# Vision tower on eight cores: search thresholds kept in PSUM, row maxima negated by a reduce, image 0's turned maxima in a bank of the score blocks

### Which function is being tuned?

```python
weights = (jnp.einsum('bsd,do->bso', x, wr) + br)[..., 0]
k = max(1, int(CAPACITY * s))
kk = k - 1 if k > 1 else 1
_, idx = jax.lax.top_k(weights, k)
sel_idx = idx[:, :kk]
```

```python
scores = jnp.einsum('bhtd,bhsd->bhts', q, k) / jnp.sqrt(jnp.float32(HD))
scores = jnp.where(causal[None, None], scores, jnp.float32(-1e+30))
att = jax.nn.softmax(scores, axis=-1)
```

### Which lines change?

Three edits.

1. The two tiles `kept` become columns 16 to 23 and 32 to 39 of the PSUM bank whose first seven columns are `totals`. What was written to and read from `top_kept` in SBUF is now written to and read from PSUM.
2. -max is made by a TENSOR_REDUCE with `negate` over an axis of one element, in place of a TENSOR_SCALAR with -1.
3. In `before()` the score blocks of image 0 have five banks; the sixth, pair[1][:, 1, :], takes both turned thirds. PE issues the first turn four blocks later (`TURN_BEHIND`), without waiting for `v_ready`, and the second after the first was copied. DVE copies the first one two blocks later (`COPY_BEHIND`).

```diff
-        kept = [P.sb(c, f"top_kept{k}", [128, CANDS + 1], I32) for k in range(2)]
+        kept = [S[3][:, 1, 16 * k + 16:16 * k + 16 + CANDS + 1].bitcast(I32) for k in range(2)]
         totals = S[3][:, 1, 0:CANDS]
...
-            v.memset(kept[0][:], 0).then_inc(top, 1)
+            v.memset(kept[0], 0).then_inc(top, 1)
...
-                then(v.tensor_reduce(after[:, CANDS:CANDS + 1].bitcast(F32), now[:].bitcast(F32), axis=AX.X, op=ALU.max))
+                then(v.tensor_reduce(after[:, CANDS:CANDS + 1].bitcast(F32), now.bitcast(F32), axis=AX.X, op=ALU.max))
...
-        first_mp = [p[:, k, :] for p in (pair[2], pair[0], pair[1]) for k in range(2)]
+        first_mp = [pair[2][:, 0, :], pair[2][:, 1, :], pair[0][:, 0, :], pair[0][:, 1, :], pair[1][:, 0, :]]
+        first_turn = pair[1][:, 1, :]
...
+        TURN_BEHIND, COPY_BEHIND = 3, 2
...
-                for q in range(2):
-                    for n in range(DONE[q - 1] if q else 0, DONE[q]):
-                        top_unit(n, 0, 0, first_mp)
-                    if q == 0:
-                        pe.wait_ge(v_ready, BO)
-                    turn(av[q], 0, q)
+                for n in range(DONE[1]):
+                    top_unit(n, 0, 0, first_mp)
+                    if n == DONE[0] + TURN_BEHIND:
+                        turn(first_turn, 0, 0)
+                pe.wait_ge(nm_copied, 1)
+                turn(first_turn, 0, 1)
...
-                nc.vector.tensor_scalar(nmh[:], mT, -1.0, None, ALU.mult).then_inc(hi, 1)
+                nc.vector.tensor_reduce(nmh[:], mT.rearrange("p t (h z) -> p t h z", z=1), axis=AX.X, op=ALU.max, negate=True)\
+                    .then_inc(hi, 1)
...
-                for q in range(2):
-                    for n in range(DONE[q - 1] if q else 0, DONE[q]):
-                        reduce(n, 0, first_mp)
-                    join(0, q)
-                    copy_turned(av[q], 0, q)
+                for n in range(DONE[1]):
+                    reduce(n, 0, first_mp)
+                    if n == DONE[0] - 1:
+                        join(0, 0)
+                    elif n == DONE[0] - 1 + COPY_BEHIND:
+                        copy_turned(first_turn, 0, 0)
+                join(0, 1)
+                copy_turned(first_turn, 0, 1)
```

### Where does the old version spend its time?

The page is one execution under the profiler, slowest core; times in us unless marked ns, Lnnn a source line. Parts: engine busy times, 40 slices in busy tenths (PEclk is TensorE's granted clock), DMA queues, the critical chain, the costliest instruction groups (busy, mean ns, idle before and its releaser), DMA issues. The chain is left out here.

```text
span 770.4 us, 19515 instructions; the slowest of 8 cores (764.3 to 770.4 us)
## 1 busy us (share of the span) xinstructions
PE 681.7 (88%) x8180; PEld 368.5 (48%) x8180; DVE 513.8 (67%) x999; ACT 389.1 (51%) x671; POOL 144.1 (19%) x133
## 2 busy tenths in 40 slices
PE   6987979996999999799657999999889799999997
PEld 4653433444665556455333444444443344555553
DVE  2576676667855653566777888788745569676765
ACT  2544353243778877577642454544546453333342
POOL 0001445791000000006236111102114100000000
PEclk9998998997999999899766999999989999999999
DMA  7530000000006540232293030300000000000000
GB/s 210 149 104 1 2 1 2 1 2 1 3 13 170 133 116 24 61 133 54 54 142 57 2 64 1 63 2 2 2 1 1 1 2 3 16 2 16 2 16 15
DMA packets 17494, 31.62 MB, mean 41 GB/s; under 512 B 5662, under 2 KB 7840, under 8 KB 16896
## 3 DMA queue, kind: packets, MB, share of 16 engines
q1 hardware_dynamic: 16832, 29.33, 16.0%
q10 hardware_dynamic: 576, 1.05, 0.4%
HBM read 25.70 MB, written 3.55 MB: 38 GB/s over the span
## 5 line engine op out<-in xcount | busy, mean ns | idle before, releaser
L1748 ACT ACTIVATE prob<-pair 128x684 f32<-128x684 f32 (+5 forms) x144 | 82.2, 596 | 84.6 <-PE pair L1657 61.2
L1767 DVE TENSOR_REDUCE mx<-pair 114x1 f32<-114x456 f32 (+3 forms) x188 | 108.0, 606 | 24.4 <-PE pair L1606 12.1
L757 ACT ACTIVATE gelu_out<-pair,b 128x514 f32<-128x514 f32 x128 | 84.5, 689 | 56.6 <-PE pair L580 56.6
L2044 ACT ACTIVATE ex_sl<-pair 128x514 f32<-128x514 f32 x88 | 52.7, 599 | 93.0 <-PE pair L1946 88.2
L2094 DVE TENSOR_TENSOR ex_hu<-ex_sl,pair 128x514 f32<-128x514 f32 x88 | 60.8, 691 | 38.8 <-PE pair L1946 36.3
L1603 PE MATMUL pair<-k_stack,q_stack 96*114 96x456 bf16 (+3 forms) x240 | 76.3, 354 | 7.8 <-DVE mx L1767 6.8
L580 PE MATMUL pair<-XN,w 64*64 64x257 f32 x1024 | 81.6, 390 | 0.9 <-ACT gelu_out L757 0.9
L1946 PE MATMUL pair<-HN,ex_w 64*64 64x257 f32 x896 | 71.5, 393 | 0.9 <-ACT ex_sl L2044 0.4
L596 PE MATMUL pair<-gelu_out,w2c 64*64 64x257 f32 x896 | 67.9, 383 | 1.1 <-ACT gelu_out L757 0.9
L1654 PE MATMUL pair<-q_stack,k_stack 98*128 98x342 bf16 (+8 forms) x288 | 60.8, 284 | 7.7 <-DVE XO L1312 3.1
L1987 PE MATMUL pair<-ex_hu,ex_w 64*64 64x257 f32 x704 | 54.2, 379 | 4.0 <-DVE we L1287 3.4
(11 more groups left out here) (255 smaller groups left out, 1244.0 us busy)
## 6 DMA issues: line engine op xcount, KB each, us to landing
gelu_out<-in_patches SPq DMA_DIRECT2D x16, 393.5 KB
XO<-sel_rows SPq DMA_DIRECT2D x40, 128.5 KB, 3.9
silu_sel_hid<-sel_rows SPq DMA_DIRECT2D x24, 128.5 KB, 3.9
q_stack<-parts_d SPq DMA_DIRECT2D x24, 128.5 KB, 5.0
parts_d<-part SPq DMA_DIRECT2D x12, 192.8 KB, 8.1
ex_w<-in_ex_w SPq DMA_DIRECT2D x2, 704.0 KB, 5.0
XN<-XN SPq DMA_DIRECT2D x8, 128.5 KB, 2.4
out<-ex_out ACTq DMA_DIRECT2D x4, 257.0 KB, 3.0
```

What stands on the lines that cost most here:

```text
L757: nc.scalar.activation(gelu_out[:, x % 2, m, q, :, :], S[(4 * x + k) % 2][:, :, 0:CH], ACT.Gelu_apprx_tanh, bias=b1[:, m:m + 1]).then_inc( ...
L1748: nc.scalar.activation(prob[(u // 2) % 3][0:m, 2 * kv:2 * kv + 2, 0:w], ps[n % 2][0:m, :, 0:w], ACT.Exp, scale=0.25).then_inc(expd, 1)
L1767: nc.vector.tensor_reduce(out, places[(NU * x + n) % len(places)][0:TB, 0:nh * w].rearrange("p (h n) -> p h n", h=nh), axis=AX.X, op=ALU.m ...
L2044: nc.scalar.activation(sl[n % 2][:], place("g", n)[:, :, 0:CH], ACT.Silu).then_inc(silu_done, 1)
```

### How fast was the old version?

| what | us |
|---|---|
| median of 3 runs (775.53 to 777.39) | 776.4 |
| the profiled execution's own time | 772.54 |
| its span, slowest core | 770.4 |
| spans of the eight cores | 764.3 to 770.4 |
| PE busy | 681.7 (88%) |
| DVE busy | 513.8 (67%) |
| ACT busy | 389.1 (51%) |
| POOL busy | 144.1 (19%) |

### Faster or slower?

Faster: a run takes 1.6% less time than it did.

| | us |
|---|---|
| before, median of 4 runs (775.53 to 778.62) | 776.89 |
| the change, median of 4 runs (763.27 to 765.08) | 764.29 |
| ratio | 0.9836, 95% interval 0.9811 to 0.9861 |
| the profiled execution of the change, its own time | 763.27 |
| its span, slowest core (core 4; the cores 756.2 to 761.3) | 761.3 |

The change is 12.6 us faster (10.8 to 14.7 by the interval), where 10.2 was forecast. Executions in which a die ran at a lower granted clock are left out of all medians and ratios; that leaves one of e2 and none of e3 and e4, so the kernels are compared by their mean span too, which is that of all cores whose granted clock over the whole run was 0.93 or more, with its standard error, the cores taken as independent.

The account below looks back on a forecast made before the run. TensorE was taken to set the pace, with two holes, in the search and ahead of image 0. Gains of 9.6 + 0.6 = 10.2 us off the 776.4 us median gave 766.2 us, range 762.8 to 770.1.

Parts of the forecast that it names:

- Part 1: Search, kept in PSUM: GpSimd's hold and TensorE's 6.7 us wait go, plus 2.9 us of clock; 9.6 us gained.
- I take nothing: Search's digit chains: no cost taken for VectorE's added PSUM reads and writes; 2.4 us kept for the range.
- (b): Rival, search: the digit's chain grows through PSUM by up to the bound, 768.6 us; 9%.
- (d): Rival, search: results through PSUM between VectorE instructions are slow; at 0.4 us a step, 780.0 us; 2%.
- Part 2: Negation by TENSOR_REDUCE: no difference by itself; in the images it moves a wait by two instructions; nothing gained.
- I cost it at nothing: Negation in the images: the hold moves by two instructions, VectorE followed by TensorE at a distance; 0 us.
- Part 3: Image 0's turns: reduces done 4.6 us earlier, most lost to a new VectorE wait on GpSimd; 0.6 us gained.
- It gets in 0.14 us before 414.25: Second join of image 0: held SCALAR_TENSOR_TENSOR enters at 414.11, near GpSimd's chain end; turn at 414.33, 0.6 us gained.
- Rival (a): Image 0's second join: held instruction enters between two GpSimd instructions; 5.2 instead of 0.6 us, 761.6 in all; 8%.
- Rival (c): No hold by GpSimd; 7.15 us belong to the instruction form's first use; 0.6 us gained, 775.8 us; 4%.
- The clock behind the second hole: Ahead of image 0: the 0.50 granted clock from 415 to 421 stays; 1.5 us either way for the range.
- the clock's term: Search: without the hole no fall to the 0.50 granted clock is expected; another 2.9 us gained.

Follow-up runs that it names:

- e2: Kernel before with only image 0's turns, banks and copies changed, negation still a TENSOR_SCALAR: 773.05 us in one execution; mean span 765.81 against 765.80 us.
- e3: Kernel before with only the negation changed, to a TENSOR_REDUCE: mean span 766.20 ± 0.83 us against 765.69 ± 0.32.
- e4: Kernel before with the TENSOR_REDUCE negation and image 0's changed turns, kept left in SBUF: mean span 763.81 ± 0.60 us, 2.0 ± 0.7 less.
- e1: Kernel before with only the kept tiles moved to PSUM: 764.53 us, ratio 0.9892; mean span 8.1 us less.
- e5: Kernel before, kept in SBUF, with GpSimd pausing after 26 of its 32 additions until the search ended: 763.48 us, ratio 0.9884.
- e9: The change measured again, unaltered, on another chip (also e9_change): 762.19 us, ratio 0.9865 to before.
- e11: The change with the tile XO moved by two floats (8 bytes) in SBUF: 761.03 us, ratio 0.9864.
- e6: The change with two unread two-SBUF-operand TENSOR_TENSORs added, one in the search, one after image 0's 13th reduce: 772.58 us in one execution.
- e10: Kernel before, kept in SBUF, with the tile XN moved by two floats (8 bytes): 766.47 us, ratio 0.9928.

### Why was the prediction right or wrong?

**Part 1, right in mechanism and in place.** The wait of 6.7 us went and the clock of 0.50 with it, 9.69 us between the same two instructions against 9.6 forecast. But both figures rest on before's core 0, where the hole had cost the most: over the eight cores the search became 9.2 us shorter in the mean, so that the low clock had cost 2.5 us (9.2 less 6.7) and not 2.9. Over the whole kernel e1 shows 8.1 ± 0.6, and e5, which removes the same hole, 8.9 ± 0.6. Whether e1 falls short of 9.2 at all is open: it does so by less than twice its error.

**"I take nothing" for PSUM, right.** From the SCALAR_TENSOR_TENSOR of a count to the TENSOR_REDUCE behind it there are 0.27 us through PSUM against 0.26 through SBUF, and the counts stayed 4.12 us apart. Rivals (b) and (d) fall. By the rule of the Trainium skill (VectorE: DVE Perf Modes, TRN2 errata) that I weighed, a digit would have grown by 0.13 us, an estimate from that page; these rows don't show it for instructions of 8 elements.

**Part 2, "I cost it at nothing", missed.** The step was that it only moves the hold by two instructions. It does, but with part 3 in place this decides which seam is met. The TENSOR_SCALAR took the seam ahead of the fourth product for itself, the TENSOR_REDUCE leaves it to the join: 1.05 us of the turn, shown by e2 against the change.

**Part 3, the hold right, its end wrong.** The 4.6 us of the reduces came out at 4.61, and the hold took most of them, as forecast. The step that failed is "It gets in 0.14 us before 414.25": it gets in one seam earlier. The term was 0.6 and measured 1.6 us. The unused seams of the search had been taken for a rule for every chain of GpSimd (they were counted as six; with a seam every 1.24 us, 19.77 / 16, five lie between 169.66 and 176.79), and they were one of only two examples, of which the other had no seam in it. Rival (a) had the right kind of mechanism, at the wrong seam: it put the entry ahead of the first product of XO, 5.2 us, and three seams stayed shut there, as e9's core 4 shows. The "for the whole instruction" of the Trainium skill (SBUF — State Buffer, two separate sides) fits the seam that was used and not those that weren't.

**The clock behind the second hole, right:** still 0.50 from 408 to 414. No gain from it, and nothing lost: from the second turn to GpSimd's first instruction in the images it was 22.07 us (414.94 to 437.01) and is 22.11 (405.88 to 427.99). Before, then now:

```profile
437.01 0.91 POOL L1861 TENSOR_TENSOR lden<-two,lden 128x342 f32<-128x342 f32 x1 [20.09 <-DVE lden L1831]
427.99 0.91 POOL L1867 TENSOR_TENSOR lden<-two,lden 128x342 f32<-128x342 f32 x1 [18.57 <-DVE lden L1837]
```

**The sum.** 9.6 + 0.6 = 10.2 was forecast. The parts measured 8.1 (e1) and 2.0 (e4) in mean spans, the whole 11.1 ± 0.6 (e9), and the medians gave 12.6 and 10.4. The median of 764.29 lies 1.9 us below the 766.2 forecast. The mis-sized term of parts 2 and 3 makes 1.0 of this, and the clock's term, 0.4 too high in the mean, takes some of it back: that the sum came so close to the 10.4 of e9 is in part luck. The rest is within what the measurement leaves open.

**Rival (c), no hold by GpSimd,** fell with e5.

### What carries over to other kernels?

A short VectorE instruction that takes microseconds is to be held against GpSimd's timeline: if its end, less its usual length, lies 0.13 to 0.14 us ahead of one of GpSimd's ends, one operand in PSUM, an operation that isn't held or a pause of GpSimd frees VectorE, and a shorter row of GpSimd shortens the hold. How long a hold lasts has to be read at its own place, as a chain of GpSimd's instructions is neither one block nor a row of open seams. Where TensorE stands behind such a hold, look at the clock after it too, and on every core: here it cost 2.3 to 3.0 us behind a wait of 6.7, and behind one of 2.0 nothing on five cores and 1.6 us on three.

### What did the runs show of the hardware that I had not expected?

- **Which seams are open is not settled.** Used, on all cores of the change and of e2, e4, e9 and e11: the one between the third and fourth product of XO. Used in e6: the one behind the first addition to R. Passed: all of L817's, up to seven in a row, and those ahead of the first, second and third product (the first two of these on one core only, e9's core 4). The length of the next instruction does not decide it, nor did moving a tile by 8 bytes open or close a seam (e10, e11); other causes were not tried.
- **Start addresses set the length of GpSimd's two-tensor instructions.** Moving one operand by 8 bytes took 128x514 additions from 1285 to 1094 ns, 15%. In the products of XO the same shift changed which were slow (1269 ns) and which fast (1097 ns).
- **What is held:** TENSOR_TENSOR and SCALAR_TENSOR_TENSOR with two SBUF operands, and a TENSOR_SCALAR from float32 to bfloat16 over 12 elements (0.89, 1.63 us). Not held: a TENSOR_REDUCE to bfloat16 over the same 12 (0.17 us), and a counting pass over 257 elements. The two held kinds part at a MEMSET: the TENSOR_SCALAR of 413.72 got in only at 414.44, 0.14 before a MEMSET's end, while the SCALAR_TENSOR_TENSOR of e3 got in at 430.80, before the MEMSET of 430.86.
- **A granted clock of 0.81** stood from 236 to 244 us on all cores of the change's profiled execution, with TensorE busy throughout (row 236:244 above), and on core 4 on to some 260. There was none in before's at that place, nor in that of e9_change, the same kernel as the change, so it isn't the change's. From the first L909 to the first addition to R it was 190.0 us in the mean of the eight cores and 186.6 in e9. In the profiled execution of e4 it stood on core 0 from 192 to 328 us.
